# WARM set from (14, 6, 3, 3) to (0, 0, 0, 0) in an attention and mixture-of-experts layer

**Profile.** One profiled execution on the slowest core, in us unless ns is written; L12 is line 12 of the kernel. 1 busy time (PEld: TensorE's weight loads), 2 busy tenths in 40 slices (PEclk: granted clock), 3 DMA queues, 4 the chain that ended last, 5 costly groups with the idle time before them and its releaser, 6 DMA issues.

```text
span 102.2 us, 2601 instructions; the slowest of 8 cores (100.6 to 102.2 us)
## 1 busy us (share of the span) xinstructions
PE 94.2 (92%) x740; PEld 84.1 (82%) x740; DVE 71.0 (70%) x127; ACT 62.0 (61%) x109; POOL 58.9 (58%) x61
## 2 busy tenths in 40 slices
PE   3957999889999999989999999999999999999970
PEld 3945999789799799879868999779999897679960
DVE  4358659998899999998039997789961380425660
ACT  5014297867386698869986792745997929510300
POOL 5056849705997929935799369940519849060000
PEclk9997599999999999999999999999999999999998
DMA  0889999963433353495334790000000000000003
GB/s 22 116 226 340 278 260 334 325 213 100 112 103 109 128 168 91 136 229 172 105 107 95 116 297 18 0 0 0 6 0 0 0 0 6 0 0 0 0 6 106
DMA packets 6493, 11.05 MB, mean 108 GB/s; under 512 B 720, under 2 KB 1616, under 8 KB 6480
## 3 DMA queue, kind: packets, MB, share of 16 engines
q1 hardware_dynamic: 6480, 10.88, 38.4%
HBM read 10.62 MB, written 0.26 MB: 106 GB/s over the span
## 4 chain that ended last, share of the span: by engine, by line
PE 74%; DMA 7%; DVE 6%; issue 4%; SPq 4%; ACT 1%; DVEq 0%; ACTq 0%
PE ffn L674 27%; PE acc L649 17%; PE ring L767 8%; PE ring L776 8%; PE ring L786 7%; DMA raw<-experts 7%; PE ring L756 4%; SPq L344 2%; PE ffn L829 1%; DVE sg L618 1%; DVE qa L594 1%; PE ring L795 1%; SPq L336 1%; SPq L329 1%; DVE e_lo L299 1%
## 5 line engine op out<-in xcount | busy, mean ns | idle before, releaser
L299 POOL TENSOR_TENSOR e_lo<-raw,e_hi 128x512 fp32r<-128x512 f32 x19 | 25.5, 1359 | 8.9 <-ACT e_hi L418 8.9
L594 DVE TENSOR_REDUCE qa<-ring 128x2 fp32r<-128x1024 f32 x16 | 19.4, 1221 | 3.6 <-PE ring L767 3.4
L418 ACT ACTIVATE e_hi<-raw 128x512 fp32r<-128x512 f32 x36 | 21.5, 625 | 0.3 <-DMA raw<-experts 0.3
L674 PE MATMUL ffn<-x_hi,e_hi 128*128 128x256 f32 x96 | 19.9, 288 | 0.0
L474 ACT ACTIVATE probs<-ring 128x1024 f32<-128x1024 f32 x16 | 16.3, 1026 | 5.7 <-PE ring L776 5.6
L674 PE MATMUL ffn<-x_hi,e_lo 128*128 128x256 f32 x96 | 19.3, 282 | 0.0
L674 PE MATMUL ffn<-x_lo,e_hi 128*128 128x256 f32 x96 | 19.2, 281 | 0.0
L299 DVE TENSOR_TENSOR e_lo<-raw,e_hi 128x512 fp32r<-128x512 f32 x17 | 16.9, 998 | 2.1 <-ACT e_hi L418 2.1
L312 POOL TENSOR_TENSOR hid<-gu,wb 128x512 f32<-128x512 f32 x10 | 13.6, 1367 | 8.1 <-DVE h_lo L317 6.1
L674 PEld LDWEIGHTS ffn<-x_hi,e_hi 128*128 128x128 f32 x96 | 15.6, 189 | 1.2
L674 PEld LDWEIGHTS ffn<-x_hi,e_lo 128*128 128x128 f32 x96 | 14.7, 188 | 0.3 <-issue 0.2
(11 more groups left out here) (111 smaller groups left out, 137.7 us busy)
## 6 DMA issues: line engine op xcount, KB each, us to landing
raw<-experts SPq DMA_DIRECT2D x36, 256.0 KB, 4.4
w_raw<-w_proj SPq DMA_DIRECT2D x2, 160.0 KB, 4.9
xs<-x SPq DMA_DIRECT2D x2, 128.0 KB, 3.5
xs<-x SPq DMA_DIRECT2D x1, 256.0 KB, 5.4
wo_raw<-w_out SPq DMA_DIRECT2D x1, 256.0 KB, 5.4
out<-xs SPq DMA_DIRECT2D x2, 128.0 KB, 2.0
cs<-cos_sin SPq DMA_DIRECT2D x1, 64.0 KB, 3.8
```

The lines of the kernel that those rows point to most:

```text
L299: on.tensor_tensor(e_lo[:, home, :], raw[:, RAW_HOME[k][0], :], e_hi[:, home, :].bitcast(F32), ALU.subtract).then_inc(done, 1)
L418: nc.scalar.activation(e_hi[:, home, :], raw[:, raw_home, :], ACT.Copy).then_inc(hi_done, 1)
L594: nc.vector.tensor_reduce(qa[:, b, head:head + 2, M_AT].bitcast(F32R), scores, AX.X, ALU.max, negate=True).then_inc(ring_by_dve, 1)
L674: mm = pe.matmul(dst, weights[:, c], half[:, c, :], start=part == 0 and c == 0, stop=part == 2 and c == DC - 1)
```

**Starting point.**

| | us |
|---|---|
| median of 3 runs | 110.89 |
| lowest and highest of them | 103.63, 110.99 |
| the profiled execution's own time | 103.77 |
| its span on the slowest core (core 7) | 102.2 |
| spans of the 8 cores | 100.6 to 102.2 |

**Computes.**

```python
def reference(x, w_attn, w_out, gate_kernel, gate_proj, up_proj, down_proj):
    xn = _layernorm(x, axis=-1)
    # _L0_attn_ref
    qkv = xn @ w_attn
    ...
    attn = softmax(rope(q) @ rope(k).T * hd ** (-0.5))
    out = (attn @ v) @ w_out
    # _L0_ffn_ref
    weights, selected = top_k(softmax(xn @ gate_kernel), 8)
    weights = weights / sum(weights)
    inter = silu(xn @ gate_proj[e]) * (xn @ up_proj[e])
    ffn = sum(weights[e] * (inter @ down_proj[e]) for e in selected)
    return x + out + ffn
```

**Patch.** The four `warm` steps issue no products. The steps themselves stay in the list, and with them the waits of `warm` 0 and `warm` 1; the memset of `zeros` stays too.

```diff
-WARM = (14, 6, 3, 3)
+WARM = (0, 0, 0, 0)
```

**Estimate beforehand.** TensorE was taken as the bound, 74% of the chain that ended last. Projections +1.1 us, expert products +0.5, less up to half for waits: +1.1 on the median of before, 112.0 us; range lowest run plus 0.4 to highest plus 2.0.

**After the run.**

| | us |
|---|---|
| median of 7 executions | 104.52 |
| lowest and highest | 104.32, 105.23 |
| the profiled execution's own time | 105.02 |
| its span on the slowest core (core 4) | 102.9 |
| spans of the 8 cores | 100.6 to 102.9 |

So the kernel is 1.0% slower. Timed a second time, it came out at 1.0058 (1.0023 to 1.0094). The kernel before also has executions near 111 us, in which cores of one die run at a clock of about 0.84; its median contains them, while every ratio here leaves them out and compares with its executions at 103.0 to 104.4 us.

What follows compares the result with a forecast made beforehand.

Steps and rivals of the forecast that it cites:

- Taking the products out frees no time on the path: Twenty zero products run from 1.60 to 5.85 us on core 0 while nothing else is ready; removal frees no path time.
- Core 7 before shows what every core will do: 1.1 us more for the projections: Twelve projection products at about half clock, 3.30 us on core 7 against 2.21 on core 0; expected on every core.
- Some 0.5 us more from the first expert products: First expert products perhaps cold too: two or three pairs of 0.24 us become twice as long.
- Waits for pieces swallow up to half of it: Before 21 us TensorE still waits here and there for pieces, which may swallow up to half of the added time.
- The sum of +1.1 us: Net slowdown forecast for the whole kernel, +1.1 us with bounds +0.3 to +2.0, about 1%.
- its first term: The projections at half clock on every core: 1.1 us more.
- its second: The first expert products perhaps cold: some 0.5 us more.
- what it took off: TensorE's waits for pieces before 21 us, which may swallow up to half.
- The strongest way to slower, +4 us with the clock back only after two expert pieces: Slower by over 2% (chance 0.17): 24 expert products take twice their 2.9 us; with projections +4 us, median 114.9 us.

Runs made afterwards that it cites:

- the thin products: All 26 zero products kept in place but cut to 128 by 16 weights and 16 columns, against the kernel before; ratio 1.0015 (0.9973 to 1.0057).

**Why the prediction was right in direction and size, and where it missed.**

**The main cause.** The change is slower because the projections now run at half the clock. The zero products brought TensorE to its full clock (2.4 GHz) before the projections, on seven of the eight traced cores. Without them the twelve projection products start every 0.265 us, the pace of 1.2 GHz, and not every 0.145 (0.58 us for four). From the last token transposes to the first expert product that makes 4.35 us instead of 2.81. With the second token block loaded late on all cores, so that the projections are on the path, the stretch from that block's statistics to the first transposed queries took 15.24 us without zero products and 13.79 with them: 1.45 us. In the real kernel this reaches the end in full only where tokens happen to land late: in the traces the chain to the first transposed queries went back to expert pieces on all eight cores before; after, on seven to the tokens in one execution and on three in another. Measured: 1.0% slower (0.5 to 1.5%), and 0.6% (0.2 to 0.9%) in a second timing. That it is the work of the zero products that brings up the clock and not their presence was shown with 26 products of 16 columns and 128 by 16 weights: on all cores the projections ran at half pace.

**Taking the products out frees no time on the path.** Right. TensorE has nothing to do before the first tokens are normalised; after the change the first transposes still waited for VectorE's `xn`, to 7.51 us on the slowest core.

**Core 7 before shows what every core will do: 1.1 us more for the projections.** Right in mechanism, a little small. The step compared only the projections, 3.30 against 2.21 us. The token transposes ahead of them run at half pace too, and the wait for `x_hi` behind them lies open; together 1.54 us (4.35 against 2.81), and 1.45 us on the whole stretch.

**Some 0.5 us more from the first expert products.** Wrong. On core 0 after, five or six expert products ran at half pace, on core 4 none, and both needed the same time from tokens to queries (15.25 and 15.24 us). The chain runs from the projections to ScalarE and VectorE, not through TensorE's expert products.

**Waits for pieces swallow up to half of it.** The step failed as a picture. The sum of +1.1 us came out, but with some luck: its first term was too small, its second was nothing, and what it took off stands for something else. It is not a share on every core but all or little: two chains race to the first query transpose. One is the expert pieces (on core 0 before, a landing at 13.71 us led to 19.73), the other the tokens and the projections. With statistics of block 1 begun at 4.40 or 4.42 us and half the clock, three cores of the change started at 19.20 to 19.95, hardly later than seven of the eight before (19.23 to 19.89); with statistics at 6.02 us it was 21.26. At the full clock, with more zero products and statistics at 5.94 us, it was 19.94, no later than with early tokens at half the clock. In the change's second trace early tokens gave 19.82 to 20.20 on four cores, and 21.46 on a fifth, whose clock fell again behind the projections.

**What was not thought of: the slowest of eight cores.** Core 7 was taken as an accident that shows the future. It is also the ordinary state of the kernel before: about one core in six (25 of 160) has a mean granted clock under 0.985 and ends 1.1 us later (in the one traced, the fall lies at the projections), and three executions of four have such a core. Against cores that keep the clock the change costs 0.8 us (101.0 to 101.8); against the slowest core, which counts, 0.6 us (102.2 to 102.8). With more zero products (14, 12, 6, 3) only 4 of 88 cores fell, and the kernel was 0.5% faster than before (0.2 to 0.9%).

**The strongest way to slower, +4 us with the clock back only after two expert pieces.** It did not happen. In the change's first trace the clock was back after at most six of the 24 expert products, in its second after at most ten, apart from the core whose clock fell again.

**The time, 112.0 us.** Its anchor was wrong: it stood on the median of before, 110.89 us, of three executions at 103.63, 110.89 and 110.99. All seven of the change's first timing lay between 104.32 and 105.23 us, near the lowest of these. The effect added to it, 1.1 us, fits the first timing, 1.0% of 103.6 us, which is 1.0 us, and is above the second, 0.6%. The range, from 0.4 us above the lowest run to 2.0 above the highest, held the time only by its low end; the centre was 7.5 us off.

**What stays open.** Why the thin products came out at 1.0015 and the change at 1.0058 and 1.0098: all run the projections at half pace, and their intervals overlap, but their mean spans (101.43 and 101.8 us) differ, and the few profiled executions can't tell whether that is only the landing of the tokens. With the 20 early zero products alone, six of eight traced cores were at half pace by the end of the projections, and yet the ratio was 0.9987 (0.9942 to 1.0032). And part of what was measured may be the landing itself: in the mean of the eight cores the statistics of block 1 started at 4.71 us in the trace before and at 5.33 in the one after, with a scatter that leaves open whether the change has to do with it. The 1.45 us of the stretch are shown; how much of them the whole kernel pays is known only as the 0.6 to 1.0% of the two timings.

**What to carry to other kernels.**

Read the clock from the pace of equal products, not only from the clock row, and do it core by core: one odd core of eight showed in advance what the change would do to the projections of all. Then look for the chain beside it: here the slower projections cost little where their own inputs came early and over a microsecond where they came late, so the price depended on landing times that differ between cores, and the slowest core pays it. Where filler products on an idle TensorE are used, look whether they also span the waits that vary; here they left one core in six behind, and nine more of them gained 0.5%.

**What the runs showed of the hardware.**

The granted clock was recorded as 1.00 in a stretch (8 to 14 us after the change) in which products of 320 columns started every 0.265 us, exactly as where the record says 0.50. One window of it, core 4 after (PEclk is the third number from the end):

```profile
10.00:12.00 2.00, 1.83 (x7) 1.86 (x8) 1.74 (x7) 1.18 (x3) 1.28 (x1) 1.00 0.84 270
```

So in these traces the record shows full speed from the start of an execution until its first change, whatever the pace. The same holds for the zero products of the kernel before: the first twenty took 4.1 to 4.6 us, over 0.2 us each, where the expert products with as many columns (256) start every 0.12 us at the full clock. They ran nearly all at the half pace themselves, beside a recorded 1.00. The Trainium skill, "TensorE: Matmul & The Clock Gate", section "Seeing it yourself", warns that the recorded clock events have been seen to be unreliable on trn2, and its section "What's actually happening" has the throttled state as the default, released by activity; the 1.2 GHz pace of the very first products here agrees with both.

A clock once gained was lost again although TensorE kept working with gaps. In the kernel before, core 7 had it busy 0.80 us of the 2 from 6 to 8 us and 1.36 of the next 2, and stood at 0.50 from 10 to 12:

```profile
6.00:8.00 2.00, 0.80 (x6) 0.59 (x5) 1.28 (x5) 0.82 (x2) 1.09 (x2) 1.00 0.87 268
8.00:10.00 2.00, 1.36 (x7) 1.21 (x8) 1.50 (x5) 0.89 (x3) 1.21 (x2) 0.77 1.15 346
```
